# Attention of a 16-sequence transformer layer: a third of the query and key rows made by on-chip copies, a deeper matrix buffer, paired value rounds and a third context buffer

## The edit

The kernel loads only 64 of the 96 rows of queries and of keys, in six pieces issued after heads 0, 1, 3, 4, 6 and 7 of the sequence before (seven pieces after heads 0, 2, ..., 12 before). The other 32 rows are copied from the first 32 on GpSimd, in groups of four heads, after heads 10, 11, 12 and 14 of the sequence before; all four groups of the first sequence are copied before the first head. A group takes two copies of 32 partitions x 1024 float32 words, and GpSimd waits for each to finish. TensorE waits for the copies of a group in place of the loads of a sequence. The ring of position matrices has six places in place of four. The four value rounds of a group are issued as two pairs. The group's result is scaled in place in one of three buffers, which are also what is stored; the output buffer is gone, and stores are issued somewhat later in SyncE's queue. Three hunks that only carry the new indices are left out below.

```diff
@@ -79,6 +79,10 @@
 
 
 A_RUNS, B_RUNS = rows_of(A_PARTS), rows_of(B_PARTS)
+
+T_PAIR = 2 * D
+T_Q_LOADED, T_Q_COPY = ((0, 0, T_PAIR), (4 * D, 2 * D, D), (5 * D, 0, D)), T_PAIR
+T_K_LOADED, T_K_COPY = ((0, 0, T_PAIR), (2 * D, 2 * D, D), (3 * D, 0, D)), 2 * T_PAIR
 
 
@@ -771,7 +775,7 @@
         GH = 4
         CT = P // GH
         U = 2 * GH
-        RR = 4
+        RR = 6
         RING = 2
         SLOTS = 2 * H
@@ -786,10 +790,10 @@
         neg = sb("t_neg", [P, RING, TT, S])
         low = sb("t_low", [P, RING, TT])
         eT = sb("t_eT", [P, 2, GH, TT, TT, P])
-        cs = sb("t_cs", [P, 2, S])
+        CS = 3
+        cs = sb("t_cs", [P, CS, S])
         inv = sb("t_inv", [P, TT, GH])
         wide = sb("t_wide", [P, GT, CT])
-        out = sb("t_out", [P, 2, S])
         tiny = sb("t_tiny", [P, 8])
         p_s = [ps(f"t_ps{i}", [P, S]) for i in range(2)]
@@ -799,7 +803,9 @@
         ident_zero = sem("t_ident_zero")
         ident_done = sem("t_ident_done")
         batch_loaded = sem("t_batch_loaded")
-        BATCH = 16 * (len(A_RUNS) + len(B_RUNS))
+        BATCH = 16 * (len(T_Q_LOADED) + len(T_K_LOADED))
+        COPIES = (10, 11, 12, 14)
+        batch_copied = sem("t_batch_copied")
         v_loaded = [sem(f"t_v_loaded{i}") for i in range(2)]
         v_copied = sem("t_v_copied")
@@ -872,8 +878,28 @@
                     if j % GH == 1 and (not fixed or n < NH):
                         copy_v(step, j // GH)
 
+                def copy_rows(b, i, subtracted):
+                    heads = slice(b % 2 * H + GH * i, b % 2 * H + GH * (i + 1))
+
+                    pool.wait_ge(batch_loaded, BATCH * (b + 1))
+                    later(pool, pool_sub, subtracted)
+                    nc.gpsimd.tensor_copy(
+                        qa[T_Q_COPY:T_Q_COPY + T_PAIR, 0, heads, :].rearrange("r h w -> r (h w)").bitcast(F32),
+                        qa[0:T_PAIR, 0, heads, :].rearrange("r h w -> r (h w)").bitcast(F32)).then_inc(batch_copied, 1)
+                    pool.wait_ge(batch_copied, 2 * (BG * b + i) + 1)
+                    nc.gpsimd.tensor_copy(
+                        kb[T_K_COPY:T_K_COPY + T_PAIR, :, heads, :].rearrange("r c h w -> r c (h w)").bitcast(F32),
+                        kb[0:T_PAIR, :, heads, :].rearrange("r c h w -> r c (h w)").bitcast(F32)).then_inc(batch_copied, 1)
+                    pool.wait_ge(batch_copied, 2 * (BG * b + i) + 2)
+
+                pool.wait_ge(ident_done, 1)
+                for i in range(BG):
+                    copy_rows(0, i, 0)
                 for n in range(NH + GH + 2):
                     head(n // U, n % U)
+                    b, j = n // H + 1, n % H
+                    if b < nb and j in COPIES:
+                        copy_rows(b, COPIES.index(j), 2 * (n + 1))
 
             @block.sync
@@ -882,7 +908,7 @@
                     later(sp, added, TT * (n - RR + 1))
                     for c in range(NT):
                         src = r_d[g][c, n - g * P, 0:NT * TB * TB].rearrange("(p x) -> p x", x=TT * TB)
-                        sp.dma_start(r[:, j % RR, c].rearrange("p t r -> p (t r)"), src).then_inc(r_loaded[j % RR], 16)
+                        sp.dma_start(r[:, n % RR, c].rearrange("p t r -> p (t r)"), src).then_inc(r_loaded[n % RR], 16)
 
                 def load_v(b, k):
-                                     ).then_inc(ctx_stored[k % 2], 16)
+                        sp.dma_start(cT_d[b, row:row + D, :], cs[j * CT:j * CT + D, G % CS, :]
+                                     ).then_inc(ctx_stored[G % CS], 16)
 
                 def batch(g, pair, u):
                     b = 2 * pair + u
-                    fixed = isinstance(b, int)
                     for j in range(H):
                         load_r(g, H * b + j, j)
                         k = j // GH
                         if j % GH == 0:
                             load_v(b, k)
-                        if j % GH == GH - 1 and (not fixed or BG * b + k >= 3):
-                            store(b + (k - 3) // BG, (k - 3) % BG)
+                        if j % GH == 1 and BG * b + k >= 4:
+                            store(b + (k - 4) // BG, (k - 4) % BG)
 
                 for g in range(NG):
@@ -963,12 +989,12 @@
                                                 start=(c == 0), stop=(c == TT - 1))
                     last.then_inc(weighed, 1)
 
-                def sums(G, par):
+                def sums(G):
 
                     pe.wait_ge(emptied, G + 1)
                     later(pe, scaled, G)
                     for t in range(TT):
-                        last = nc.tensor.transpose(p_i[:, t * P:(t + 1) * P], cs[:, par, t * P:(t + 1) * P], ident[:])
+                        last = nc.tensor.transpose(p_i[:, t * P:(t + 1) * P], cs[:, G % CS, t * P:(t + 1) * P], ident[:])
                     last.then_inc(summed, 1)
 
@@ -990,24 +1016,23 @@
                         if not fixed or 1 <= n <= NH:
                             turn(n - 1, j - 1, t)
                         G = 2 * step + k // GT - 1
-                        if k % GT in (6, 10, 14) and (not fixed or 0 <= G < NGR):
-                            weigh(G, (k // GT - 1) % 2, (k % GT - 6) // 4)
+                        if k % GT in (6, 14) and 0 <= G < NGR:
+                            for c in range(2):
+                                weigh(G, (k // GT - 1) % 2, (k % GT - 6) // 4 + c)
                         G = 2 * step + k // GT - 2
-                        if k % GT == 2 and (not fixed or 0 <= G < NGR):
-                            weigh(G, k // GT % 2, TT - 1)
                         if k % GT == 4 and (not fixed or 0 <= G < NGR):
-                            sums(G, k // GT % 2)
+                            sums(G)
                         if k % GT == 9 and (not fixed or 0 <= G < NGR):
                             widen(G)
 
-                pe.wait_ge(batch_loaded, BATCH)
+                pe.wait_ge(batch_copied, 2)
                 score(0, 0, 0)
 
                 def batch(b, last=False):
                     for s in range(H // U):
                         for j in range(U):
-                            if s == H // U - 1 and j == U - 1 and not last:
-                                pe.wait_ge(batch_loaded, BATCH * (b + 2))
+                            if j % GH == GH - 1 and not (last and s == H // U - 1 and j == U - 1):
+                                pe.wait_ge(batch_copied, 2 * (BG * b + (U * s + j) // GH + 2))
                             head(H // U * b + s, j)
 
@@ -1023,12 +1048,12 @@
 
                     dve.wait_ge(scored, TT * n + t + 1)
                     if t == 0:
-                        dve.wait_ge(r_loaded[j % RR], HEAD * (2 * step + j // RR + 1))
+                        dve.wait_ge(r_loaded[n % RR], HEAD * (n // RR + 1))
                     later(dve, turned, TT * (n - RING) + t + 1)
                     nc.vector.memset(tiny[:, t:t + 1], 0.0)
                     nc.vector.tensor_tensor_reduce(out=neg[:, j % RING, t, :].rearrange("p (c r) -> p c r", r=TB),
                                                    in0=p_s[t % 2][:].rearrange("p (c r) -> p c r", r=TB),
-                                                   in1=r[:, j % RR, :, t, :], scale=-0.25,
+                                                   in1=r[:, n % RR, :, t, :], scale=-0.25,
                                                    scalar=3.0e38, op0=ALU.add, op1=ALU.min,
                                                    accum_out=low[:, j % RING, t:t + 1]).then_inc(added, 1)
@@ -1038,11 +1063,10 @@
                     sums = p_i[:].rearrange("p (t j w) -> p t j w", j=GH, w=CT)[:, :, :, D]
                     nc.vector.reciprocal(inv[:], sums).then_inc(inverted, 1)
 
-                def scale(G, par, stores):
+                def scale(G):
 
                     dve.wait_ge(spread, G + 1)
-                    later(dve, ctx_stored[par], STORE * stores)
-                    nc.vector.tensor_tensor(out[:, par, :], cs[:, par, :], p_i[:], ALU.mult).then_inc(scaled, 1)
+                    nc.vector.tensor_tensor(cs[:, G % CS, :], cs[:, G % CS, :], p_i[:], ALU.mult).then_inc(scaled, 1)
 
                 def head(step, j):
@@ -1076,11 +1100,11 @@
                     to = eT[:, j // GH % 2, j % GH, :, 2 * half:2 * half + 2, :].rearrange("p c t q -> p t c q")
                     nc.scalar.activation(to, p_t[half][:], ACT.Exp, scale=(1.0 if half else -1.0)).then_inc(exped, 1)
 
-                def empty(G, par):
+                def empty(G):
 
                     act.wait_ge(weighed, TT * (G + 1))
-                    later(act, scaled, G - 1)
-                    nc.scalar.activation(cs[:, par, :], p_c[:], ACT.Copy).then_inc(emptied, 1)
+                    later(act, ctx_stored[G % CS], STORE * (G // CS))
+                    nc.scalar.activation(cs[:, G % CS, :], p_c[:], ACT.Copy).then_inc(emptied, 1)
 
                 def head(step, j):
                     if j % GH == GH - 1 and (not fixed or 7 <= n):
```

(34 more changed lines are left out.)

## What the kernel has to compute

```python
h = layernorm(x) * (1 + ca) + sa
q, k, v = heads(h @ Wq + bq), heads(h @ Wk + bk), heads(h @ Wv + bv)       # B=16, H=16, S=512, D=16
pos_emb = dist_emb[arange(S)[:, None] - arange(S)[None, :] + M - 1]        # M=256, indices clamp/wrap
scores = q @ k.T + einsum('bhld,lrd->bhlr', q, pos_emb) + einsum('bhrd,lrd->bhlr', k, pos_emb)
probs = softmax(scores / sqrt(D))
ctx = (probs @ v) merged over heads
x = x + ga * (layernorm(ctx @ Wo + bo + h) * ln_gamma + ln_beta)
h2 = layernorm(x) * (1 + cb) + sb
x = x + gb * sum over the two best of 8 experts (h2 @ We.T + be)
```

## Where the time went without the edit

| | us |
|---|---|
| median of 3 runs (lowest to highest) | 3222.78 (3215.72 to 3230.64) |
| profiled execution, its own time | 3231.58 |
| span of its profile | 3229.8 |
| TensorE busy | 2704.9 (84%) |
| VectorE busy | 2028.0 (63%) |
| GpSimd busy | 1657.7 (51%) |
| ScalarE busy | 1625.3 (50%) |
| bytes moved by DMA | 809.43 MB, mean 251 GB/s |

### Its profile

The page is one execution under the profiler, slowest core; times in us unless marked ns, Lnnn a source line. Parts: engine busy times, 40 slices in busy tenths (PEclk is TensorE's granted clock), DMA queues, the critical chain, the costliest instruction groups (busy, mean ns, idle before and its releaser), DMA issues. The chain is left out here.

```text
span 3229.8 us, 51083 instructions
## 1 busy us (share of the span) xinstructions
PE 2704.9 (84%) x18316; PEld 1928.8 (60%) x18316; DVE 2028.0 (63%) x5579; ACT 1625.3 (50%) x2037; POOL 1657.7 (51%) x1358
## 2 busy tenths in 40 slices
PE   4677297888887988948998899999988959999998
PEld 2444287787777877835665565665655634555454
DVE  4665165666665656646666666666666648888885
ACT  2333255454554545527777677777776722222221
POOL 2333223323323233227777677777777735665565
PEclk7888677677776767759999999999999979999999
DMA  3999889999999999999999999999999832222110
GB/s 97 229 217 217 164 305 348 368 345 336 359 340 347 361 346 354 357 293 286 305 300 289 268 301 298 300 281 301 293 279 290 266 137 69 75 69 96 69 49 22
DMA packets 504781, 809.43 MB, mean 251 GB/s; under 512 B 236825, under 2 KB 266849, under 8 KB 469969
## 3 DMA queue, kind: packets, MB, share of 16 engines
q1 hardware_dynamic: 440528, 647.27, 61.0%
q10 hardware_dynamic: 51456, 117.46, 16.3%
q0 software_dynamic: 12544, 41.43, 4.3%
HBM read 465.95 MB, written 340.05 MB: 250 GB/s over the span
## 5 line engine op out<-in xcount | busy, mean ns | idle before, releaser
L847 POOL TENSOR_SCALAR t_neg<-t_neg,t_low 128x512 f32<-128x512 f32 x512 | 796.2, 1566 | 325.8 <-DVE t_low L1029 325.7
L729 DVE TENSOR_TENSOR d_r<-d_pq,d_r 128x1024 f32<-128x1024 f32 x512 | 620.6, 1224 | 440.7 <-PE d_pq L656 310.3
L1029 DVE CUSTOM_DVE_ANT_1 t_neg<-t_ps,t_r 128x512 f32<-128x512 f32 x1024 | 680.5, 686 | 281.1 <-issue 280.3
L704 ACT ACTIVATE d_r<-d_pk 128x1024 f32<-128x1024 f32 x512 | 520.0, 1030 | 523.3 <-PE d_pk L669 462.8
L1077 ACT ACTIVATE t_eT<-t_pt 128x1024 f32<-128x1024 f32 x512 | 522.6, 1021 | 273.6 <-PE t_pt L949 273.5
L949 PE MATMUL t_pt<-t_ident,t_neg 128*128 128x128 f32 x4096 | 633.9, 278 | 0.4 <-ACT t_eT L1077 0.3
L656 PE MATMUL d_pq<-d_win,d_q 96*128 96x128 bf16 x4096 | 501.1, 287 | 103.0 <-POOL d_q L608 76.0
L949 PEld LDWEIGHTS t_pt<-t_ident,t_neg 128*128 128x128 f32 x4096 | 532.6, 145 | 87.5 <-issue 10.9
L669 PE MATMUL d_pk<-d_win,d_k 96*128 96x128 bf16 x4096 | 479.2, 276 | 104.7 <-POOL d_k L608 61.9
L608 POOL COPY d_q<-d_q 32x4096 f32<-32x4096 f32 x64 | 236.5, 3697 | 597.2 <-DMA d_q<-q_chunks_scratch 597.2
L656 PEld LDWEIGHTS d_pq<-d_win,d_q 96*128 96x128 bf16 x4096 | 439.5, 189 | 136.0 <-POOL d_q L608 84.0
(11 more groups left out here) (143 smaller groups left out, 2417.0 us busy)
## 6 DMA issues: line engine op xcount, KB each, us to landing
r_scratch<-d_r SPq DMA_DIRECT2D x256, 1024.0 KB, 8.2
t_r<-r_scratch SPq DMA_DIRECT2D x1024, 256.0 KB, 8.3
d_q<-q_chunks_scratch ACTq DMA_DIRECT2D x64, 512.0 KB, 8.2
d_q<-q_chunks_scratch ACTq DMA_DIRECT2D x128, 256.0 KB, 11.6
t_kb<-k_chunks_scratch ACTq DMA_DIRECT2D x32, 512.0 KB, 9.2
q_chunks_scratch<-a_part SPq DMA_DIRECT2D x96, 128.0 KB, 3.7
q_rows_scratch<-a_part SPq DMA_DIRECT2D x96, 128.0 KB, 2.5
k_chunks_scratch<-a_part SPq DMA_DIRECT2D x96, 128.0 KB, 3.5
```

The costliest lines, as they stand in the source:

```text
L704: nc.scalar.activation(r[lc % 2][:, :, n * KR:(n + 1) * KR], pk[n % 2][:].rearrange("p r l -> p l r"), ACT.Copy).then_inc(k_out, 1)
L729: nc.vector.tensor_tensor(part, pq[n % 2][:], part, ALU.add).then_inc(q_added, 1)
L847: nc.gpsimd.tensor_scalar(neg[:, j % RING, t, :], neg[:, j % RING, t, :], low[:, j % RING, t:t + 1], None, ALU.subtract).then_inc(pool_sub, 1)
L1029: nc.vector.tensor_tensor_reduce(out=neg[:, j % RING, t, :].rearrange("p (c r) -> p c r", r=TB), in0=p_s[t % 2][:].rearrange("p (c r) -> p ...
```

## A guess before measuring

The prediction took attention to be DMA-bound, with GpSimd's copies as a second limit: 2.8 us less for each of 16 sequences, 45 us, minus some 5 us for copies at the start, giving 3182 us (3145 to 3222).

## Measured

The kernel now needs 1.6% less time.

The changed kernel takes 3168.78 us (median of 4 runs, 3165.36 to 3172.08), beside 3219.25 us for the kernel before: a ratio of 0.984, 95% interval 0.9807 to 0.9872, so 50.5 us or 1.6% less. The profiled span went from 3229.8 to 3168.1 us.

The account below looks back on a forecast made before the run.

Parts of the forecast that it names:

- DMA sets the pace of attention: Attention before the change: DMA engines at 1.04 of their time, 4.55 us a head; TensorE alone needs 3.97 us.
- A DMA-bound head would cost 4.23 to 4.32 us: Attention: fewer query and key bytes make a DMA-bound head cheaper, 58 to 82 us less over 256 heads.
- The estimate by bytes (5%): Query and key loads in attention: 13 of 262 MB go, or 5%; by the time of packets it is 7%.
- GpSimd's copies: Heads 10 to 14: copies about 1.0 us each, 25.5 us in all; eleven other heads 43.7, together 69 us a sequence.
- The six-place ring lets DMA run ahead, and the limits mesh to about 70 us a sequence: During GpSimd's copies: DMA runs ahead, but its limit and GpSimd's won't mesh fully, giving about 70 us a sequence.
- A sequence would save 2.8 us, from 72.8 to 70: Attention: 2.8 us less for each of 16 sequences, so 45 us less.
- The copies at the start cost 5 us: Start of attention: the copies made there cost some 5 us of the gain back.
- Paired rounds are worth nothing: Value rounds in attention: pairs and third buffer save only switching on TensorE, worth nothing while DMA is the limit.
- The loads land too late for the copies: Head 10: GpSimd waits for last loads, pipeline stops some 5 us a sequence more, 3260 us; slower had chance 0.10.

## Afterwards

### Why the prediction was right in its time and wrong in some of its steps

The forecast was 3182 us (3145 to 3222) and faster; measured were 3168.78 us beside 3219.25 us.

The main cause: loading 64 of 96 query and key rows makes cheaper the heads that the DMA engines held up, and the ring of six position matrices keeps DMA at work while GpSimd copies the other rows. Neither does it alone. With the ring, the paired rounds and the third buffer but all 96 rows loaded, the kernel took 3225.02 us (ratio to the kernel before 1.0015). With the loading and copying but a ring of four, single rounds and two buffers it took 3215.08 us (0.9977). The changed kernel with nothing but its ring cut to four places took 3238.38 us (1.0049), where the changed kernel takes 3168.78 us (0.984). TensorE's clock is not the cause by itself: its mean granted clock in attention was 0.97 before and 0.99 in the changed kernel, but it was 1.00 with the loading and copying alone, at 4.50 us a head.

- **DMA sets the pace of attention.** Right. Before, the DMA share was 1.04 with 4.55 us a head. With 64 rows loaded, the ring of six and GpSimd's copies left out it was 1.05 with 4.08 us a head, and the kernel took 3126.52 us. The Trainium skill, "DMA: Bandwidth & Descriptors", section "Issuing engines are not separate DMA queues", says that transfers issued by different engines run on the same 16 DMA engines and interleave. The trace agrees: with the loading alone changed, two heads during the key loads of ScalarE's queue took 5.24 and 5.52 us, against a mean of 4.50, at a DMA share of 1.06 to 1.07, though the position matrices come by SyncE's queue.
- **A DMA-bound head would cost 4.23 to 4.32 us.** Too high: 4.08 us or less, since TensorE was busy for 97% of the time in that kernel too. In engine time a head took 1.04 x 4.53 = 4.71 us before and 1.05 x 4.08 = 4.28 us without copies. Of the 0.43 us less, 0.33 are the third of ScalarE's queue, which carries the queries and keys (22.1% of 4.53 us is 1.00 us, 16.3% of 4.08 is 0.67). The rest, 0.10 us, came from SyncE's queue (81.3% of 4.53 us, 87.7% of 4.08), whose bytes a head did not change. The estimate by bytes (5%) was the worse of the two, since in the kernel before ScalarE's queue took 22.1 / 35.13 = 0.63% per MB in 800 us and SyncE's 81.3 / 196.45 = 0.41%.
- **GpSimd's copies.** Right in size. A copy was to take 1.0 us and took 1.03; heads 10 to 14 of a sequence, in which GpSimd makes the copies, were to take 25.5 us and took 25.8; the other eleven were to take 43.7 us and took 42.9. A sequence was to be at least 69 us by this sum and is 68.7. So GpSimd sets the pace in the five heads with copies, and in the later ones, where it waits again, TensorE's own pace of 4.03 us does; DMA no longer sets the pace. Without the copies of 14 sequences the kernel is 42 us faster.
- **The six-place ring lets DMA run ahead, and the limits mesh to about 70 us a sequence.** This is the step that failed, in the weight given to it. The ring was named as something that helps while GpSimd copies, and it got no price, so that the gain read as one of bytes. The ring is a condition. With nothing but the ring cut to four places, 50 us of gain become 20 us of loss (3238.38 beside 3217.58 us). In the three stretches of 10 us that the copies touch, the DMA share is then 0.99, 0.66 and 0.80, where it is 1.06, 0.89 and 0.85 with six places, and the mean over 800 us is 0.95. With the loading alone changed (ring of four, single rounds, two buffers) the kernel took 3215.08 us, and with its copies left out 3149.68 us (0.9768): a ring of four loses the gain only where it has the copies to bridge. That the time came out all the same owes something to luck: the same reasoning, put to the kernel with its ring cut to four, gave 3170 to 3190 us, where 3238.38 were measured.
- **A sequence would save 2.8 us, from 72.8 to 70.** Too little: with six places the limits meshed fully. From the first to the last score product a sequence took 71.8 us before and 68.4 us after, 3.4 less, so 55 us over 16 sequences in place of 45. The 72.8 us were the pace of the middle 900 us. The forecast came to 40 us less than the kernel before, and 50.5 us less were measured: these 10 us and the 5 us of the next step cover the difference.
- **The copies at the start cost 5 us.** Wrong, and small: the first two copies took 2.1 us before TensorE could begin, yet the first score product started at 1432.1 us instead of 1440.3, and the first transposes at 1440.3 instead of 1444.2, about as much earlier as the stage's first query load was issued (1407.9 instead of 1412.0). So the 5 us are not to be seen.
- **Paired rounds are worth nothing.** Right in the outcome: with single rounds put back the kernel took 3169.14 us. The reason given, that they save switching on TensorE, was wrong: in stretches without waits four heads took 16.12 us with pairs and 15.86 us with single rounds, so pairs cost 0.26 us per four heads. This does not show in the kernel's time. A possible reason, not tested: with single rounds GpSimd stood waiting for keys before 9 copies, 5.3 us in 800, which is about 0.46 us a sequence, and two groups of four heads at that pace save 0.52. With a ring of four, the kernel with pairs and three buffers took 3238.38 us and the one with single rounds and two buffers 3215.08 us, a difference of the same sign; what of it is the pairs was not told apart.
- **The loads land too late for the copies.** This way to a slower kernel did not occur. In 900 us GpSimd stood idle 6.9 us before the first copies of 52 groups, 0.13 us each, where a stop of some 5 us a sequence was priced. With single rounds it began to show, with the 5.3 us above.

What stays open: the third buffer with its in-place scaling was not run by itself. It takes three buffers of 2 KB a partition in place of four, beside the 16 KB that the two more places of the ring take; whether it has an effect on time of its own is not shown.

### What to carry to other kernels

When an on-chip copy replaces loads, look at what the copy holds up: here the buffers of the loads that set the pace filled while it ran, and DMA idled. The gain in bytes came only where the buffers covered that stretch, so price the stretch (here 25.8 us for five heads) against the number of places, and run each half of the change alone before crediting either. The bytes of the two queues were not worth the same here (0.63 and 0.41% of share per MB), so take the price of a queue from its share and its MB.

### What the runs showed of the hardware that was not expected

- Copies of 32 partitions on GpSimd took 1.03 us for 1024 words and 3.70 us for 4096 words. An estimate from these two sizes is (3697 - 1030) / 3072 = 0.87 ns a word and about 0.14 us that does not grow with the words.
- With a third of the query and key bytes gone and no copies, the moved rate in 800 us rose from 291 to 305 GB/s at nearly the same share (1.04 and 1.05).
- Some of the stops in attention went with a lower granted clock, others did not. In the kernel before, one stretch of 10 us had TensorE busy for 7.28 us and a granted clock of 0.83, between stretches at 1.00 (2.4 GHz):

```profile
2000.00:2010.00 10.00, 10.00 (x78) 6.36 (x77) 7.12 (x31) 8.63 (x12) 9.21 (x8) 1.00 1.06 321
2010.00:2020.00 10.00, 7.28 (x42) 4.54 (x43) 4.10 (x20) 4.20 (x6) 3.81 (x4) 0.83 1.06 353
2020.00:2030.00 10.00, 10.00 (x81) 6.58 (x78) 7.27 (x32) 8.87 (x13) 9.19 (x8) 1.00 1.01 267
```

With all 96 rows loaded and the ring of six, a stretch with TensorE busy for 7.09 us kept 1.00. The changed kernel had a mean of 0.99 over 900 us, where the kernel before had 0.97.
